# A gated LoRA feed-forward kernel: a seventh warm-up matmul, expert ids loaded first, and earlier casts of B in step 1

### Which function is being tuned?

```python
low_c, low_e = x @ common_wi_a.T, x @ experts_wi_a[ids].T
h   = relu(x @ wi.T + 2 * low_c @ common_wi_b.T + 2 * low_e @ experts_wi_b[ids].T)
o   = h @ wo.T + 2 * (h @ common_wo_a.T) @ common_wo_b.T + 2 * (h @ experts_wo_a[ids].T) @ experts_wo_b[ids].T
out = x + o
```

### What does the change do?

WARM_UP goes from 6 to 7. The load of the ids is issued ahead of wi's first piece and not between its two halves. SyncE reads ids 2 and 3 just ahead of the loads of A that use them, and ids 4 to 7 behind wo's loads, where before it read all six in a row ahead of the load of step 1's x. ScalarE casts step 1's B behind the activations m = 1 and m = 3 instead of m = 3 and m = 5.

```diff
-    WARM_UP = 6
+    WARM_UP = 7
...
+            sp.dma_start(idt[:, :], ids.rearrange("(o n) -> o n", o=1)).then_inc(ids_in, 16)
             for k in range(KD):
                 sp.dma_start(w_raw[:, 0, k * 2 * P:(k + 1) * 2 * P], wi_t[0][:, k * 2 * P:(k + 1) * 2 * P]).then_inc(wi0_in[k], 16)
-                if k == 0:
-                    sp.dma_start(idt[:, :], ids.rearrange("(o n) -> o n", o=1)).then_inc(ids_in, 16)
             sp.wait_ge(ids_in, 16)
...
             load_b(0)
-            expert += [sp.value_load(idt[0:1, n:n + 1], min_val=0, max_val=E - 1) for n in range(PAIR, B)]
             load_x(1)
-            for b in range(PAIR):
-                load_a(1, b)
+            for n in range(PAIR):
+                expert.append(sp.value_load(idt[0:1, PAIR + n:PAIR + n + 1], min_val=0, max_val=E - 1))
+                load_a(1, n)
             sp.wait_ge(common_zero, 1)
...
                 sp.dma_start(w_raw[:, i, :], wo_t[i]).then_inc(wo_in[i], 16)
+            expert += [sp.value_load(idt[0:1, n:n + 1], min_val=0, max_val=E - 1) for n in range(2 * PAIR, B)]
             load_bo(0)
...
                     hidden_hi(0, m)
-                    if m in (3, 5):
-                        split_b_hi(1, m // 2 - 1)
+                    if m in (1, 3):
+                        split_b_hi(1, m // 2)
                 ranks_in_hi(1)
```

### Where does the old version spend its time?

The page is one execution under the profiler, slowest core; times in us unless marked ns, Lnnn a source line. Parts: engine busy times, 40 slices in busy tenths (PEclk is TensorE's granted clock), DMA queues, the critical chain, the costliest instruction groups (busy, mean ns, idle before and its releaser), DMA issues.

```text
span 119.6 us, 1980 instructions
## 1 busy us (share of the span) xinstructions
PE 114.3 (96%) x728; PEld 105.0 (88%) x728; DVE 58.4 (49%) x104; ACT 47.6 (40%) x94; POOL 41.0 (34%) x60
## 2 busy tenths in 40 slices
PE   6799999979999999999999999999999999999991
PEld 6678889858889999988889999988889999999990
DVE  4681879699966241125336244325336035526121
ACT  4554619934983321123773324123333103323100
POOL 2032178999989420207375004707000020000000
DMA  3997989999685016114100015114200001111121
GB/s 86 368 257 242 300 270 384 366 370 321 164 248 221 5 35 193 38 47 153 66 5 0 0 36 146 40 49 127 92 0 0 0 9 40 44 44 44 44 93 44
DMA packets 8748, 14.93 MB, mean 125 GB/s; under 512 B 1042, under 2 KB 5138, under 8 KB 8738
## 3 DMA queue, kind: packets, MB, share of 16 engines
q1 hardware_dynamic: 8018, 13.49, 35.2%
q10 hardware_dynamic: 720, 1.31, 3.2%
HBM read 12.70 MB, written 2.10 MB: 124 GB/s over the span
## 4 chain that ended last, share of the span: by engine, by line
PE 87%; POOL 4%; ACT 3%; DMA 3%; DVE 0%; issue 0%; POOLq 0%
PE bank_o L732 36%; PE bank_h L627 30%; PE bank_o L728 5%; PE bank_h L661 5%; PE bank_o L627 5%; POOL b_stack L276 4%; DMA x_raw<-in_x_t 3%; PE bank_low L678 2%; ACT hid L379 2%; PE bank_o L751 1%; PE bank_low L627 1%; PE bank_h L704 1%; ACT b_stack L367 1%; PE bank_o L742 1%; ACT xT L357 1%; PE bank_o L693 0%
## 5 line engine op out<-in xcount | busy, mean ns | idle before, releaser
L732 PE MATMUL bank_o<-wcat,hid 128*128 128x272 f32 x336 | 45.1, 289 | 0.0
L732 PEld LDWEIGHTS bank_o<-wcat,hid 128*128 128x128 f32 x336 | 43.4, 188 | 0.0
L627 PE MATMUL bank_h<-xT,wiT 128*128 128x512 f32 x156 | 41.6, 410 | 0.7 <-ACT xT L357 0.7
L627 PEld LDWEIGHTS bank_h<-xT,wiT 128*128 128x128 f32 x156 | 29.6, 199 | 6.5 <-ACT xT L357 1.0
L475 DVE SCALAR_TENSOR_TENSOR hid<-bank_h,hid 128x512 fp32r<-128x512 f32 x26 | 17.3, 687 | 14.1 <-ACT hid L379 14.1
L379 ACT ACTIVATE hid<-bank_h 128x512 fp32r<-128x512 f32 x26 | 14.8, 597 | 18.8 <-PE bank_h L661 18.5
L552 DVE TENSOR_TENSOR o_sb<-bank_o,x_nat 128x256 f32<-128x256 f32 x16 | 6.7, 423 | 19.3 <-PE bank_o L751 17.2
L276 POOL TENSOR_TENSOR b_stack<-b_raw,b_stack 32x1024 fp32r<-32x1024 f32 x6 | 14.3, 2391 | 3.9 <-ACT b_stack L367 3.8
L661 PEld LDWEIGHTS bank_h<-low_stack,b_stack 128*128 128x128 f32 x52 | 8.7, 189 | 2.4 <-DVE low_stack L475 1.0
L267 POOL CAST a_stack<-a_raw 128x192 fp32r<-128x192 f32 x8 | 3.4, 421 | 20.5 <-DMA a_raw<-in_rec_a 20.5
L402 ACT ACTIVATE rank_sb<-bank_o 128x64 fp32r<-128x64 f32 x14 | 3.2, 225 | 18.0 <-PE bank_o L732 18.0
(11 more groups left out here) (58 smaller groups left out, 105.5 us busy)
## 6 DMA issues: line engine op xcount, KB each, us to landing
b_raw<-in_rec_b SPq DMA_DIRECT2D x8, 512.0 KB, 4.8
x_nat<-in_x_n SPq DMA_DIRECT2D x4, 512.0 KB, 5.8
out<-o_sb SPq DMA_DIRECT2D x16, 128.0 KB, 1.7
x_raw<-in_x_t SPq DMA_DIRECT2D x6, 256.0 KB, 3.0
w_raw<-in_wo_t SPq DMA_DIRECT2D x4, 256.0 KB, 5.4
w_raw<-in_wi_t ACTq DMA_DIRECT2D x3, 256.0 KB, 4.5
a_raw<-in_rec_a SPq DMA_DIRECT2D x8, 96.0 KB, 2.8
bo_raw<-in_rec_bo SPq DMA_DIRECT2D x8, 96.0 KB, 4.0
```

The costliest lines, as they stand in the source:

```text
L627: nc.tensor.matmul(up_bank(q, m)[:, :], wiT_at(sw, k, m), xT[q % 2][sx][:, k, :], start=start, stop=False)
L732: last = nc.tensor.matmul(bank_o[g % NO][:, 0:WIN], hid[q % 2][sh][:, m, tok], wcat[sw][:, m, win], start=(m == 0 and i == 0), stop=(m == ...
```

### How long did it take before?

| | |
|---|---|
| median of 3 runs | 121.5 us |
| the profiled execution's own time | 121.4 us |
| its span | 119.6 us |
| TensorE matmul busy | 114.3 us (96%) |
| VectorE / ScalarE / GpSimd busy | 58.4 / 47.6 / 41.0 us |
| granted TensorE clock, mean | 1.00 |
| bytes moved by DMA | 14.93 MB |

### What happened to the run time?

Change in run time: -0.86%.

The changed kernel takes 120.64 us against 121.53 us before, medians of 20 runs each; the ratio is 0.9914 (95% interval 0.989 to 0.9937), about 1.05 us less (the two medians differ by 0.89). The other 14 spread from 119.56 to 121.22 us. The profiled one took 120.92 us, with a span of 119.1 us against 119.6, and so lies in the upper part of these.

A forecast was written before the change was run, and what follows sets the result against it. TensorE was taken to set the end, busy 114.3 of 119.6 us. From 121.5 us, 1.6 for the faster start and 0.2 for the earlier casts were taken off, giving 119.7 us, range 119.1 to 121.2.

The forecast's parts named there:

- What is won before the 26th microsecond: TensorE, whole kernel: it hardly waits behind the 26th microsecond, so time won before then should reach the end.
- The seventh warm-up matmul: TensorE's start: fills most of the 0.71 us gap, some 8 fewer slow matmuls, 1.5 to 1.8 us saved.
- The earlier casts of B: First rank matmul of step 1: take away GpSimd's excess, 0.5 us at most, of which 0.2 may be left.
- Wi's first piece: First weight load: reading ids first delays it about 0.35 us; its cast still ends before ScalarE's, near 4.5 us.

### Why the prediction came out as it did

The forecast was 119.7 us in the range 119.1 to 121.2; the kernel takes 120.64, by the ratio 1.05 us less and not 1.8. The direction was right, for a reason that was not in the sum: that the time lies in the range is luck.

The main cause: SyncE's order of reads and loads. The kernel before with that order alone runs at 0.9868 of its time (0.9833 to 0.9904); the whole change with the old order put back runs at 0.9988 (0.9955 to 1.002), so that at most a small part of the gain, some 0.3 us, is left there. Before, six reads of ids at 0.56 us each kept SyncE from issuing any load from 7.26 to 10.60 us, and the DMA queues sank to 59 GB/s from 10.6 to 11.6 us. The new order fills that hole, and step 1's loads go out 2.1 to 3.2 us earlier.

How this reaches the end: the first rank matmul of step 1 starts when GpSimd has finished B's low parts. Before, that was at 25.88 us, for two reasons: GpSimd got A at 14.46 us, and behind the common matrix it waited 0.45 us for ScalarE's cast of B, whose place lies behind TensorE's first tiles. In the profiled execution of the whole change A came no earlier (14.71 us) and the gain is the lost wait alone. In the two others with the new order where A came earlier, the rank matmul was earlier still: 24.65 us with A at 13.58 (six warm-ups), 24.89 with A at 14.25 (the new order alone), against 25.54. How the mean gain of 1.05 us is shared between the two is not shown.

Which half of the order does it, the ids ahead of wi or the four reads moved back, was not tried apart. Nor were the seventh warm-up or the earlier casts tried alone with the old loads. An estimate from the rows before: either could bring at most the 0.45 us of GpSimd's wait, as long as A lands when it did.

Point by point:

- What is won before the 26th microsecond was to reach the end, since TensorE hardly waits behind it. This step failed for all but the first half microsecond. TensorE's win stops at the first rank matmul of step 1, which waits for GpSimd; TensorE can shorten GpSimd's chain only by the 0.45 us for which that waited for ScalarE's cast, and the rest of the chain starts from the load of A. In the profiled execution TensorE was 1.32 us earlier at its 18 matmuls of the next tiles, and the rank matmul started 0.48 us earlier; the wait grew from 0.83 to 1.67 us. That start plus 93.5 to 93.6 us is the span in all traces whose clock stayed up behind it, also in one where it came at 30.31 us (A and the common matrices loaded ahead of x).
- The seventh warm-up matmul was to close the gap of 0.71 us and save 1.5 to 1.8 us. The gap did close and the 24 first matmuls did get quicker, but neither needed the seventh: with six warm-ups the gap was 0.38 us, since x's first half landed earlier in that trace too, and the 24 matmuls took 6.84 us against 6.92 with seven. What made them quicker stays open. With the old load order and seven warm-ups x's cast began at 4.19 us and the gap was 0.44 us, and yet they took 6.48; before, with a gap of 0.71 us, they took 7.96. Taking the seventh away cost nothing at the end either (0.9896 of the time before, 0.9853 to 0.9939). The term was priced for a stretch of which all but 0.45 us is slack.
- The earlier casts of B were to bring up to 0.5 us, of which 0.2 would be left. The wait that this term counts on, 0.45 us on GpSimd, did go away, but moving the casts wasn't needed for it. With the casts alone put back the kernel stays at 0.9869 (0.9817 to 0.9921), since ScalarE reaches the old places in time once TensorE and the loads are earlier. With the old load order they even made ScalarE wait 1.27 us for B.
- Wi's first piece was to come 0.35 us later for standing behind the ids. It didn't: its cast started at 3.80 us against 3.85, and x's first half came 0.6 us earlier.
- The order of the four later reads had no term in the sum at all, though the hole of 3.3 us between two loads stood in the timeline of SyncE.

GpSimd as the limit was shown by leaving out three quarters of its subtraction of the common matrix, 1.66 us: the rank matmul then started at 24.27 us, now held by VectorE's low ranks, and the time was 119.53 us (six executions, 119.07 to 119.82).

### What carries over to other kernels?

Before time that is won at the front of an engine is booked to the end, find the next place where that engine waits for another one, and follow that other chain back to its own start; here it began with a load that the win didn't touch. Register reads on the engine that issues the loads are issue time: six of them in a row cost 3.3 us without a load issued, and the queues ran low for the microsecond behind it. A load moved forward doesn't only help its reader: it delays its neighbours, and moves the operations behind them beside others with which they collide.

### What did the runs show of the hardware?

- With A and the common matrices ahead of x, VectorE's operations on SBUF operands took as long as the GpSimd subtractions beside them: 2.44 us for a 96x256 scaling and 2.44 us for a 32x256 subtraction, which take 0.42 and 0.50 us in the whole change's trace, and 2.89 us for an x subtraction that normally takes 0.69. Activations' low parts, which read PSUM, took 0.69 us beside the same GpSimd work in the other traces. The Trainium skill, in "SBUF — State Buffer", section "Who interferes with whom", says that VectorE and GpSimd share a pair of SBUF ports. Of VectorE's two-port modes it says that "Whoever issues first gets the shared pair for the whole instruction", and that a VectorE instruction with two SBUF inputs contends with a GpSimd instruction that reads SBUF. The durations here agree.
- The slow start of TensorE differed between executions in kernels that are the same up to 17 us: with six warm-ups and the new load order, the 24 matmuls took 6.84 us in one trace (a gap of 0.38 us ahead of them) and 5.88 us in another (0.30 us). The granted clock stood at 1.00 in the windows of this stretch, before the change and after, so the rise has to be read from the number of matmuls. The Trainium skill, in "TensorE: Matmul & The Clock Gate", section "What's actually happening", says that the number of slow matmuls at the start varies from run to run; these traces agree.
- A lead of TensorE that ends in a wait can cost time, as one trace suggests. With the new load order alone, in the profiled execution, it waited 2.19 us for GpSimd; the windows behind that (the columns as above) show the granted clock at 0.50, that is 1.2 GHz:

```profile
22.70:24.90 2.20, 0.01 (x1) 0.04 (x1) 2.08 (x4) 1.19 (x2) 2.14 (x2) 1.00 1.06 375
24.90:26.00 1.10, 1.10 (x4) 1.00 (x5) 1.09 (x2) 0.55 (x2) 1.02 (x2) 0.61 1.02 277
26.00:27.00 1.00, 1.00 (x4) 0.72 (x3) 0.69 (x1) 0.07 (x1) 0.92 (x3) 0.50 1.00 299
27.00:28.00 1.00, 1.00 (x4) 0.81 (x3) 0.00 (x0) 0.00 (x0) 0.86 (x3) 0.50 1.03 334
28.00:30.00 2.00, 2.00 (x11) 1.79 (x11) 1.45 (x3) 0.81 (x2) 1.79 (x4) 0.86 0.57 187
```

  Its span is the start of the rank matmul plus 95.1 us, 1.5 us more than where the clock stayed up. Behind the wait of 1.67 us in the whole change's trace the clock stayed at 1.00, and so it did behind one of 2.01 us with the casts put back. With the old load order it fell to 0.50 (27 to 30 us) behind two shorter waits, of 0.56 and 0.81 us. So the length of the last wait alone doesn't tell whether the clock falls. With the shortened subtraction, where the wait was 0.52 us, none of 6 executions lost clock. That waits ahead of the rank matmul are what lets it fall in the changed kernel's 6 of 20 is an inference, as those have no trace here.
- A load issued 2.7 us earlier landed no earlier in the profiled execution (GpSimd's cast at 14.71 us against 14.46 before): in the old order A took about 2.8 us from issue to landing, in the new one 5.3 to 6.1. That it stood in a full queue fits the 373 GB/s at that time, against 59 before.
